# Neighbourhood attention: queries and keys of a head and batch in one of four 32-row groups

### What is the reference?

```python
def _L0_conv_ref(x, w_qkv, b_qkv, rpb, w_proj, b_proj):
    B, C, H, W = x.shape                      # 2, 64, 56, 56
    d = C // NH                               # 8
    qkv = xh @ w_qkv.T + b_qkv
    qkv = qkv.reshape(B, H, W, 3, NH, d).transpose(3, 0, 4, 1, 2, 5)
    q = qkv[0] * scale
    k = qkv[1]
    v = qkv[2]
    ...
    attn = jnp.einsum('bnhwd,bnhiwjd->bnhwij', q, kw)
    ...
    attn = attn + bias[None]
    a = jax.nn.softmax(attn.reshape(B, NH, H, W, K * K), axis=-1)
    a = a.reshape(B, NH, H, W, K, K)
    out = jnp.einsum('bnhwij,bnhiwjd->bnhwd', a, vw)
    out = out.transpose(0, 2, 3, 1, 4).reshape(B, H, W, C)
    out = out @ w_proj.T + b_proj
    return jnp.transpose(out, (0, 3, 1, 2))
...
x = x + _L0_conv_ref(_gn(x), ...)
x = _L1_conv_ref(x, ...)
t = t + _L2_attn_ref(...); t = t + _L2_ffn_ref(...)
t = t + _L3_attn_ref(...); t = t + _L3_ffn_ref(...)
```

### What was edited?

The two tiles for each of queries and keys become one. A pair w (twice the head plus the batch) has its rows in the 32-row group w % 4. The score product reads only these 32 rows, so nothing has to be cleared. Four pairs are loaded before the first product; after that a pair's load waits for the weighing of the pair four before it. The number and size of the loads stay.

```diff
--- before.py
+++ after.py
@@ -336,13 +336,14 @@
             return ctx.enter_context(nc.psum_tensor(f"na_{what}", shape, F32))
 
         V_all = sb("V_all", [VR, B * NV * HEADS * VN_NA + VT])
-        QS, KS = ([sb(f"{w}{b}", [P, N], F32R) for b in range(B)] for w in ("QS", "KS"))
+        QS, KS = (sb(w, [P, N], F32R) for w in ("QS", "KS"))
+        SPLITS = 4 * hd
+        PLACED = P // SPLITS
         short = [B * HEADS * VN_NA * n for n, (y, x) in enumerate(V_BLOCKS) if y + VY > HH]
         project_natten(nc, core, wqk, wv, qk, V_all, [V_all[:, c:c + B * HEADS * VN_NA] for c in short]
-                       + [V_all[:, B * NV * HEADS * VN_NA:], *(x[:].bitcast(F32) for x in QS)],
-                       [x[:].bitcast(F32) for x in KS])
+                       + [V_all[:, B * NV * HEADS * VN_NA:]], [])
         bias_loaded, bias_ready, mask_loaded = map(sem, ("bias_loaded", "bias_ready", "mask_loaded"))
-        qk_loaded = [sem(f"qk_loaded{b}") for b in range(B)]
+        qk_loaded = [sem(f"qk_loaded{b}") for b in range(PLACED)]
         s_ready, biased, exp_done, t_ready, weighed, o_taken, o_turned, rec_done, o_done, idle_done = map(
             sem, ("s_ready", "biased", "exp_done", "t_ready", "weighed", "o_taken", "o_turned", "rec_done", "o_done",
                   "idle_done"))
@@ -377,6 +378,17 @@
                 eng.wait_ge(t_copied_dve, DVE_TILES * i + mine)
             else:
                 eng.wait_ge(t_copied_act, (NT - DVE_TILES) * i + s + 1 - mine)
+        def place_queries_and_keys(sp, w):
+
+            h, b = divmod(w, B)
+            part, row = P * N, hd * N
+            for half in range(2):
+                first_row = SPLITS * (w % PLACED) + 2 * hd * half
+                for dst, first, copies in ((QS, half * part, [0, 2]), (KS, C * N, [part, 2])):
+                    sp.dma_start(dst[first_row:first_row + 2 * hd, :].bitcast(F32), bass.AP(
+                        qk.tensor, h * row + b * 2 * part + first, [copies, [N, hd], [1, N]])
+                    ).then_inc(qk_loaded[w % PLACED], 16)
+
         with nc.Block() as block:
             @block.sync
             def _(sp):
@@ -388,18 +400,11 @@
                         sp.wait_ge(bias_ready, h + 1)
                         sp.dma_start(gathered[:].rearrange("p y x -> p (y x)"), bass.AP(rpb_pad.tensor, h * (BH * BW), [[BW, QY], [1, QX], [1, GY * BW]])
                                      ).then_inc(bias_loaded, 16)
-                        for b in range(B):
-
-
-                            sp.wait_ge(weighed, HT // SIDE * h + UG * (b + 1) + 1)
-                            part, row = P * N, hd * N
-                            for half in range(2):
-                                at = slice(2 * hd * half, 2 * hd * (half + 1))
-
-                                for dst, first, copies in ((QS, half * part, [0, 2]), (KS, C * N, [part, 2])):
-                                    sp.dma_start(dst[b][at, :].bitcast(F32), bass.AP(
-                                        qk.tensor, h * row + b * 2 * part + first, [copies, [N, hd], [1, N]])
-                                    ).then_inc(qk_loaded[b], 16)
+                        for w in range(PLACED) if h == 0 else range(B * (h + 1), min(B * (h + 2), B * HEADS)):
+                            if w >= PLACED:
+
+                                sp.wait_ge(weighed, W0 + UG * (w - PLACED + 1))
+                            place_queries_and_keys(sp, w)
 
             @block.gpsimd
             def _(pool):
@@ -424,14 +429,16 @@
             def _(pe):
                 def scores(i, s):
                     hp, b, t = place(s)
+                    w = B * hp + b
+                    at = slice(SPLITS * (w % PLACED), SPLITS * (w % PLACED + 1))
                     if t == 0:
-                        pe.wait_ge(qk_loaded[b], 64 * (HEADS_PER * i + hp + 1))
+                        pe.wait_ge(qk_loaded[w % PLACED], 64 * (w // PLACED + 1))
                     if s >= BANKS:
 
                         pe.wait_ge(biased, NT * i + s - BANKS + 1)
                     ty, tx = divmod(t, TILES_X)
-                    k = KS[b][:].rearrange("p (y x) -> p y x", x=WW)
-                    pe.matmul(psS[0:QT, s % BANKS, 0:KT], QS[b][:, QT * t:QT * t + QT],
+                    k = KS[at, :].rearrange("p (y x) -> p y x", x=WW)
+                    pe.matmul(psS[0:QT, s % BANKS, 0:KT], QS[at, QT * t:QT * t + QT],
                               k[:, FIRST_Y[ty]:FIRST_Y[ty] + KY, FIRST_X[tx]:FIRST_X[tx] + KX],
                               start=True, stop=True).then_inc(s_ready, 1)
 
```

### What did one profiled run look like?

The page is one execution under the profiler, slowest core; times in us unless marked ns, Lnnn a source line. Parts: engine busy times, 40 slices in busy tenths (PEclk is TensorE's granted clock), DMA queues, the critical chain, the costliest instruction groups (busy, mean ns, idle before and its releaser), DMA issues. The chain is left out here.

```text
span 2726.3 us, 46924 instructions; the slowest of 8 cores (2688.9 to 2726.3 us)
## 1 busy us (share of the span) xinstructions
PE 2377.2 (87%) x16365; PEld 1483.3 (54%) x16365; DVE 1738.2 (64%) x4106; ACT 1486.9 (55%) x3217; POOL 881.5 (32%) x807
## 2 busy tenths in 40 slices
PE   3688888736999999999999999999677896999993
PEld 2577676534555555555555555555245554566652
DVE  5566666553867777676776767677233553887752
ACT  4376777512466666666666666665412452566671
POOL 1100110001566666666666666566400000100000
PEclk9798898755899999999999999999876895898895
DMA  4110110012001001010100101010113002000001
GB/s 147 51 41 35 45 37 36 14 35 64 4 12 40 20 12 48 12 48 12 42 18 15 48 12 48 11 42 17 48 53 62 3 1 58 4 18 14 13 18 28
DMA packets 71973, 87.58 MB, mean 32 GB/s; under 512 B 39320, under 2 KB 61818, under 8 KB 70178
## 3 DMA queue, kind: packets, MB, share of 16 engines
q1 hardware_dynamic: 71738, 84.57, 10.6%
HBM read 46.35 MB, written 26.63 MB: 27 GB/s over the span
## 5 line engine op out<-in xcount | busy, mean ns | idle before, releaser
L1428 ACT ACTIVATE a_prob<-a_psS 128x448 f32<-128x448 f32 (+1 forms) x1800 | 877.7, 534 | 568.6 <-PE a_psS L1336 552.6
L1458 DVE TENSOR_REDUCE a_part_max<-a_psM 128x1 f32<-128x448 f32 (+1 forms) x1600 | 1005.0, 674 | 282.5 <-PE a_psM L1321 273.5
L1229 POOL TENSOR_TENSOR a_sums<-a_prob 128x448 f32<-128x448 f32 x672 | 768.3, 1149 | 492.1 <-ACT a_prob L1428 489.0
L1336 PE MATMUL a_psS<-a_QS,a_KS 128*128 128x448 f32 (+1 forms) x1800 | 710.2, 408 | 3.3 <-ACT a_prob L1428 3.3
L1321 PE MATMUL a_psM<-a_KS,a_QS 96*128 96x448 f32 (+1 forms) x1792 | 682.6, 411 | 11.5 <-DVE a_part_max L1458 3.7
L1336 PEld LDWEIGHTS a_psS<-a_QS,a_KS 128*128 128x128 f32 x1800 | 350.8, 197 | 428.0 <-ACT a_prob L1428 384.1
L1321 PEld LDWEIGHTS a_psM<-a_KS,a_QS 96*128 96x128 f32 (+1 forms) x1792 | 491.7, 286 | 75.7 <-DVE a_part_max L1458 46.7
L1351 PE MATMUL a_psO<-a_prob,a_V 128*32 128x448 f32 (+1 forms) x3456 | 412.5, 549 | 0.0
L511 ACT ACTIVATE na_S<-na_S,na_low 112x280 f32<-112x280 f32 x448 | 224.0, 524 | 127.7 <-DVE na_low L543 125.8
L434 PE MATMUL na_psS<-na_KS,na_QS 128*112 128x280 f32 x448 | 181.7, 407 | 72.1 <-DMA na_KS<-scratch_na_qk 71.8
L445 PE MATMUL na_psT<-ident,na_S 112*100 112x112 f32 (+1 forms) x1344 | 220.1, 279 | 10.8 <-ACT na_probT L499 9.1
(11 more groups left out here) (273 smaller groups left out, 2129.3 us busy)
## 6 DMA issues: line engine op xcount, KB each, us to landing
scratch_a_part<-a_O SPq DMA_DIRECT2D x56, 224.0 KB
a_sides<-scratch_a_part SPq DMA_DIRECT2D x8, 1568.0 KB, 8.1
scratch_na_qk<-np_parts SPq DMA_DIRECT2D x14, 448.0 KB, 2.6
na_QS<-scratch_na_qk SPq DMA_DIRECT2D x32, 196.0 KB
na_KS<-scratch_na_qk SPq DMA_DIRECT2D x32, 196.0 KB
scratch_a_den<-a_D SPq DMA_DIRECT2D x224, 1.8 KB
a_rec<-scratch_a_rec SPq DMA_DIRECT2D x8, 392.0 KB
scratch_a_normed<-a_whole SPq DMA_DIRECT2D x8, 392.0 KB, 2.4
```

Of the source, the lines that this page charges most:

```text
L1229: pool.tensor_tensor(sums[:, k % SUMS, :], prob[:, n % PROBS, :], prob[:, (n + 1) % PROBS, :], ALU.add).then_inc(paired, 1)
L1336: pe.matmul(psS[:, n % RING, 0:TB], KS[u % 2][:, P * c:P * (c + 1)], QS[u % 2][:, TB * s:TB * (s + 1)], start=True, stop=True).then_inc(s_ ...
L1428: act.activation(prob[:, n % PROBS, :], psS[:, n % RING, 0:TB], ACT.Exp, scale=scale).then_inc(exp_done, 1)
L1458: dve.tensor_reduce(part_max[0:QC, seg[0] % 2, at:at + len(pairs)], psM[0:QC, bank:bank + len(pairs), 0:KB], AX.X, ALU.max).then_inc(item_ ...
```

### How long did it take before?

| What | Value |
|---|---|
| time before, median of 3 runs | 2708.74 us (2708.31 to 2710.07) |
| span of the profiled execution, slowest core | 2726.3 us (cores 2688.9 to 2726.3) |
| TensorE matmul busy, share of the span | 2377.2 us, 87% |
| VectorE, ScalarE, GpSimd busy | 1738.2, 1486.9, 881.5 us |
| attention stage here changed, 408 us from 108 to 516 us | TensorE busy 347.86, VectorE 279.85, ScalarE 300.45 us |
| granted TensorE clock in that stretch | 0.90 of full speed |
| HBM traffic in that stretch | 37 GB/s on average |
| traffic between 108 and 126 us, while query and key loads run | 50 to 59 GB/s |

### What did the forecast say?

The prediction took stages running one after another as the bound, so attention savings count in full. Waits -42, clears -6 and bias +5 summed to -43 us, giving 2666 us, range 2648 to 2705 us.

### Faster or slower?

New time over old: 1.1095, so slower.

The kernel became slower: 3009.83 us (3009.69 to 3012.47, 4 runs) against 2709.2 us, a ratio of 1.1095 with a 95% interval of 1.1046 to 1.1143. In the trace the score products run from 101.9 to 809.3 us, 707.4 us, where they took 110.1 to 514.2 us, 404.1 us. That is 303.3 us more. Between these two traces the span grew by 281.8 us: the scores began 8.2 us sooner, and what comes behind them took 13.3 us less, so the whole loss lies in this stage.

The account below looks back on a forecast made before the run.

Parts of the forecast that it names:

- What sets the pace of the stage: Neighbourhood attention, about 108 to 516 us: loads and TensorE's own work set the pace; TensorE busy 348 us, waiting 71.8 us.
- The waits for queries and keys: TensorE in the attention: fourteen of 15 waits, 47 us, should go; 42 us counted because ScalarE gives some back.
- The two clears of the key tiles ahead of the value sums: VectorE, ahead of value sums TensorE waits for: two KS clears of 2.67 us each go, saving about 6 us.
- The bias of head 1, loaded behind four pairs of queries and keys: Bias rows queue behind four pairs, not two: sums start near 149 us, ready near 156, costing some 5 us once.
- The products with 32 rows: Score products on TensorE: same columns as before, so no change in duration.
- The forecast's strongest way to a loss: Quarter-array products keep TensorE's clock at 1.2 GHz; 348 busy us stretch by a third, kernel about 2785 us; slower overall: 0.15.

### Why was the prediction wrong?

The forecast was 2666 us, a gain of 43 us; the kernel took 3009.83 us against 2709.2 us, a loss of 301 us. The main cause is the 32-row score product (112 queries with 280 keys) between turns (transposes of a tile's result) that use the whole array: TensorE pauses at each change between the two, 0.43 us for a tile, and its clock stays at 1.2 GHz. With this product alone put into the kernel before, it took 3028.08 us; with a score product of 64 rows it took 3020.48 us, and with one of 65 rows 2723.48 us.

**What sets the pace of the stage: right.** The forecast took TensorE and its waits for keys and queries as the pace. With only the loads issued earlier, and 128-row products kept, the kernel took 2655.4 us, a ratio of 0.9774 (0.9741 to 0.9807).

**The waits for queries and keys, forecast to give 42 us: right in kind, too small.** All waits but the first went (71.8 us to 25.3 us in the changed kernel). With only the loads issued earlier, the scores took 59.6 us less, for 46.9 us of waits: the forecast had some of the time given back by ScalarE, and instead the granted clock rose, from 0.89 to 0.96 between 200 and 400 us (0.85 to 0.91 on the eight cores before, 0.96 to 1.00 after).

**The two clears of the key tiles ahead of the value sums, forecast at 6 us: right.** The value sums began at 60.60 us and not at 66.88 us; in no trace that keeps the clears does a core begin them before 66.1 us.

**The bias of head 1, loaded behind four pairs of queries and keys, forecast as a loss of 5 us: the delay came, the loss did not.** Its sums began at 149.7 us, where about 149 us had been forecast, but the third pair, with pairs of 44 us, began only near 190 us. Whether it would have cost 5 us at the old pace was not tried.

**The products with 32 rows, forecast as unchanged: this is the step that failed.** Their duration did stay (0.57 us against 0.56 us at the same clock). What changed is how far they overlap their neighbours. At 1.2 GHz in both kernels, a tile's score and turn took 0.80 us of TensorE from start to start before, and 1.23 us after. Over 448 tiles the difference of 0.44 us (1.23 against 0.79 to 0.80) is some 197 us. The stage lost 303 us and was spared 46.5 us of waits, so about 153 us are left, which by this arithmetic come from the clock at 1.2 GHz where it had been 0.90 of full speed on average. Another working agrees roughly: with the scores and turns of the changed kernel issued two by two, so with half of the changes, a core that stayed at 1.2 GHz took 90.9 us less for the scores; twice that is some 182 us for the pauses and leaves 168 us for the clock. The two shares are estimates and not measured apart. The Trainium skill's page "TensorEngine Tiling (Array Packing)", section Key Properties, says: "Changing tiling mode (not just tile) drains the TensorE"; its section on the available configurations has modes of 32 and of 64 rows beside the one without row tiling. The trace agrees: 64 rows pause (1.24 us for a tile) and 65 rows do not (0.79 us).

**The forecast's strongest way to a loss, put at 2785 us: right in kind, wrong in its reason and its size.** It had the clock stay low since a quarter of the rows is active. The clock did stay at 0.50, but not for that: a 64-row product had the low clock (0.50) and a 65-row product 0.78 to 0.86 on the eight cores, not far below the 0.85 to 0.91 before; and full 128-row products had it as well (0.50, 3077.92 us) once a small product of 32 rows and 16 columns stood ahead of each, while the same small product over 128 rows left it at 0.88 (2733.28 us). In its size it had the clock alone, with a third of TensorE's 348 busy us (116 us) where the estimates above give 153 to 168 us, and not the pauses, which are the larger share.

How the pauses hold the clock down is not settled, nor whether it is the pauses or the changes of kind behind them. With fewer of them it can rise, but need not: with scores and turns issued two by two, one core stayed at 1.2 GHz (its scores took 616.5 us) and another rose to 2.4 GHz at about 170 us (396.6 us). The Trainium skill's page "TensorE: Matmul & The Clock Gate", section "What's actually happening", has the gate follow how busy the engine has been. In the changed kernel's trace TensorE has a record running for all of the 200 us between 200 and 400 us, at 0.50; so by the busy time of the records alone the trace does not agree, and the measurement decides. A busy figure of modelled matmul ends is no sign that the array works without pauses.

### What carries over to other kernels?

Before a matmul's rows are cut to the data, look at what stands before and after it on TensorE: a product of 32 or 64 rows between products over the whole array took 1.23 to 1.24 us for a tile where 65 or 128 rows took 0.79 to 0.80 us, and the clock stayed down with it. The zeros in the spare rows cost no time here: the product took 0.56 us over 128 rows and 0.57 us over 32. What a product does to its neighbours is not in its own duration, so compare the times from start to start. When a change joins a layout and an earlier load, ask whether the load can be had alone: moving one wait gave about 2% (a ratio of 0.9774), with no new layout.

### What was not expected of the hardware?

- A change between a 32-row and a whole-array product costs some 0.22 us at 1.2 GHz (the mean of 0.14 us into the turn and 0.29 us out of it) and some 0.15 us at 2.4 GHz.
- The same program can stay at 1.2 GHz through a whole stage on one core and rise to 2.4 GHz on others: with the scores two by two the cores' spans ran from 2676.4 to 2909.5 us in one execution.
- Taking 47 us of waits away came with a higher clock and gave nearly 60 us.
- A cut in columns may bring a pause too; no run tried it alone. In the kernel before, at 1.2 GHz, the products that weigh the values (32 columns) start 0.66 us after the turn ahead of them, where a score starts 0.44 us after it:

```profile
117.21 0.73 PE L445 MATMUL na_psT<-ident,na_S 112*100 112x112 f32 x3
117.87 0.79 PE L463 MATMUL na_psO<-na_probT,na_V_all 100*32 100x112 f32 x24
```

- With many loads issued in a row, the issue itself grew slow: 0.35 to 1.03 us each up to the eleventh load on SyncE's queue, then mostly 3.07 to 3.27 us and once 9.69 us. The first score did not wait for these. That queue in the changed kernel:

```profile
84.75 0.59 SPq L388 DMA_DIRECT2D na_QS<-scratch_na_qk  x1
...
88.50 3.26 SPq L388 DMA_DIRECT2D na_QS<-scratch_na_qk  x1
91.80 3.27 SPq L388 DMA_DIRECT2D na_KS<-scratch_na_qk  x1
...
95.75 9.69 SPq L388 DMA_DIRECT2D na_KS<-scratch_na_qk  x1
```
